# The turn of the local outputs between the two halves of the key projections

## The diff under test

In the list of bank uses, on ScalarE and on TensorE, the first item of `fill[i, 1]` comes first, then the turn `la_otr` (on ScalarE its copy), then the rest of `fill[i, 1]`. VectorE's program is as before.

```diff
@@ the order in which the two banks are taken
         uses += [("r_xtr", i - 2)] * router(i)
-        uses += fill[i, 1]
+        uses += fill[i, 1][:1]
         uses += [("la_otr", i)] * la(i)
+        uses += fill[i, 1][1:]
         uses += [("r_logit", i - 2)] * router(i)
         uses += [("la_out", i)] * la(i)
@@ ScalarE
-                def inputs(i, s, later=False):
-                    for use in fill[i, s]:
+                def inputs(i, s, later=False, part=slice(None)):
+                    for use in fill[i, s][part]:
@@
-                    inputs(i, 1)
+                    inputs(i, 1, part=slice(0, 1))
                     if la(i):
                         use = ("la_otr", i)
                         pj.wait_full(act, use)
                         nc.scalar.activation(OT[:].rearrange("p a (c q) -> p c a q", c=2 * PER),
                                              pj.bank(use)[:].rearrange("p (c a q) -> p c a q", c=2 * PER, a=2),
                                              ACT.Copy).then_inc(pj.emptied["A"], 1)
+                    inputs(i, 1, part=slice(1, None))
                     if xa(i) and queries_now:
                         exps(j, (0, 1))
@@ TensorE
-                def inputs(i, s):
-                    for use in fill[i, s]:
+                def inputs(i, s, part=slice(None)):
+                    for use in fill[i, s][part]:
@@
-                    inputs(i, 1)
+                    inputs(i, 1, slice(0, 1))
                     if la(i):
                         pe.wait_ge(lo_done.sem, lo_done.at(i, 1))
                         turn_pair(("la_otr", i), O)
+                    inputs(i, 1, slice(1, None))
                     if router(i):
                         use = ("r_logit", i - 2)
```

## What the kernel has to compute

```python
def _L0_attn_ref(hidden_states, Wq, Wk, Wv, Wo, gamma, beta):
    q = (hidden_states @ Wq.T).reshape(b, t, H, D)
    k = (hidden_states @ Wk.T).reshape(b, t, H, D)
    v = (hidden_states @ Wv.T).reshape(b, t, H, D)
    q = _feature_map(q, gamma, beta)
    k = _feature_map(k, gamma, beta)
    q = q * D ** (-0.5)
    attn = jnp.einsum('bqhd,bkhd->bhqk', q, k) ** 2
    mask = jnp.tril(jnp.ones((t, t), dtype=bool))
    attn = jnp.where(mask, attn, 0.0)
    o = jnp.einsum('bhqk,bkhd->bqhd', attn, v)
    z = jnp.sum(attn, axis=-1)
    o = o / (jnp.swapaxes(z, 1, 2)[..., None] + EPS)
    o = o.reshape(b, t, H * D)
    return o @ Wo.T
...
x = _layernorm(x + _L0_attn_ref(x, ...), axis=-1)
x = _layernorm(x + _L0_xattn_ref(x, ctx_2048, ...), axis=-1)
x = _layernorm(x + _L0_ffn_ref(x, ...), axis=-1)
```

## The kernel as it stood

| | |
|---|---|
| time, median of three | 1201.83 us |
| profiled execution's own time | 1205.47 us |
| its span | 1203.6 us |
| TensorE matmul busy | 1080.6 us (90%) |
| TensorE weight load busy | 840.3 us (70%) |
| ScalarE busy | 501.3 us (42%) |
| VectorE busy | 481.2 us (40%) |
| GpSimd busy | 443.8 us (37%) |
| TensorE waiting for `O` before a turn, 40 to 340 us | 3.6 us in 8 times |
| TensorE waiting for `OT` (L525) before a projection, same window | 2.6 us in 3 times |

### Profiler output for the unedited kernel

The page is one execution under the profiler, slowest core; times in us unless marked ns, Lnnn a source line. Parts: engine busy times, 40 slices in busy tenths (PEclk is TensorE's granted clock), DMA queues, the critical chain, the costliest instruction groups (busy, mean ns, idle before and its releaser), DMA issues. The chain is left out here.

```text
span 1203.6 us, 29092 instructions
## 1 busy us (share of the span) xinstructions
PE 1080.6 (90%) x10278; PEld 840.3 (70%) x10279; DVE 481.2 (40%) x1268; ACT 501.3 (42%) x1301; POOL 443.8 (37%) x565
## 2 busy tenths in 40 slices
PE   5878988899798999999979999989469999999997
PEld 2456666766445777777557777866349899999996
DVE  2345565755482233233345666652591000000422
ACT  0525546445432333333245666663213334333342
POOL 2023121311147877778546663321144100200433
PEclk9999999999998999999989999998779999999999
DMA  6059839031093565645281110100066655655672
GB/s 199 19 171 359 303 101 321 2 99 54 13 336 110 167 192 160 194 146 156 85 327 37 37 38 21 35 3 2 8 225 221 207 157 187 203 164 169 223 225 80
DMA packets 116522, 173.19 MB, mean 144 GB/s; under 512 B 17440, under 2 KB 94096, under 8 KB 114960
## 3 DMA queue, kind: packets, MB, share of 16 engines
q1 hardware_dynamic: 89936, 128.46, 33.1%
q0 software_dynamic: 9696, 26.75, 6.8%
q10 hardware_dynamic: 16784, 16.49, 4.1%
HBM read 105.07 MB, written 65.27 MB: 142 GB/s over the span
## 5 line engine op out<-in xcount | busy, mean ns | idle before, releaser
L2613 PE MATMUL bank<-m_XGT,m_w 128*128 128x128 f32 x1248 | 149.1, 279 | 0.0
L2613 PEld LDWEIGHTS bank<-m_XGT,m_w 128*128 128x128 f32 x1248 | 145.9, 196 | 0.9 <-issue 0.8
L2627 PE MATMUL bank<-w,m_HT 128*128 x624 | 141.0, 379 | 0.0
L2627 PEld LDWEIGHTS bank<-w,m_HT 128*128 128x128 f32 x624 | 115.7, 190 | 14.1
L2445 ACT ACTIVATE m_HT<-bank,m_b 128x128 f32<-128x128 f32 x312 | 89.2, 368 | 82.9 <-PE bank L2613 82.9
L1622 PE MATMUL bank<-m_W,m_XGT 128*128 x316 | 107.6, 463 | 0.2 <-issue 0.2
L2405 POOL DMA_INDIRECT m_GA<-ys,r_pos x32 | 31.5, 984 | 130.7 <-SPq L2360 121.6
L1479 ACT ACTIVATE m_XGT<-bank 128x256 f32<-128x256 f32 x79 | 30.3, 384 | 118.4 <-DVE m_US L1566 116.3
L1236 POOL DMA_INDIRECT GA<-ys,r_pos x64 | 64.5, 1008 | 31.1 <-issue 16.7
L1558 DVE TENSOR_TENSOR m_H<-bank,m_SG 128x176 f32<-128x176 f32 x79 | 27.0, 341 | 121.0 <-ACT m_SG L1483 121.0
L1416 POOL DMA_INDIRECT xs<-X,r_pos x64 | 63.9, 998 | 26.7 <-issue 14.5
(11 more groups left out here) (379 smaller groups left out, 2262.2 us busy)
## 6 DMA issues: line engine op xcount, KB each, us to landing
m_w<-in_m_w SPq DMA_DIRECT2D x35, 1024.0 KB, 5.3
xs<-zeros SPq DMA_DIRECT2D x1, 10112.0 KB, 34.2
ys<-zeros SPq DMA_DIRECT2D x1, 10112.0 KB, 34.5
ys<-m_US ACTq DMA_DIRECT2D x79, 128.0 KB
m_GS<-xs SPq DMA_DIRECT2D x72, 128.0 KB
w<-in_m_w SPq DMA_DIRECT2D x8, 1024.0 KB, 14.2
m_W<-in_w SPq DMA_DIRECT2D x2, 2816.0 KB, 13.1
xs<-zeros SPq DMA_DIRECT2D x1, 4992.0 KB, 20.0
```

The costliest lines, as they stand in the source:

```text
L2613: last = nc.tensor.matmul(BU[i][:, c * P:(c + 1) * P], w1[:, b, m, lo:lo + P], XGT[:, b % 2, m * P:(m + 1) * P], start=m == 0, stop=m == K ...
L2627: last = nc.tensor.matmul(BY[b % 2][:, 0:DIM], HT[:, b % 2, c, :], w2[:, bass.ds(e, 1), c, :], start=c == 0, stop=c == CH - 1)
```

## Forecast, written ahead of the run

Bound by TensorE's program order with two banks taken in rotation; 2.1 + 3.7 + 0.3 - 0.6 = 5.5 us, less half a microsecond of slack, on 1201.83 us gave 1206.8 us, range 1203.0 to 1209.5.

## Timing with the edit

Run time stayed within half a per cent, up by 0.4%.

The changed kernel took 1205.38 us (median of 23 runs, 1201.31 to 1209.63), the kernel before 1200.74 us in 23 runs beside it: ratio 1.004, 95% interval 1.0029 to 1.0052, slower by 4.6 us. The forecast was 1206.8 us, which is 5.0 us above the 1201.83 us of three runs that it started from.

The account below looks back on a forecast made before the run.

Parts of the forecast that it names:

- The rounds with own keys (2 and 4): Rounds 2 and 4: second half waits for first half's bank, output projection starts 1.05 us later; 2.1 us for both.
- The rounds with cross keys (3 and 5): Rounds 3 and 5: local outputs ready late, so the output projection starts 1.85 us later; 3.7 us for both.
- Round 1: Round 1: no router's logits, so the output projection takes the turn's bank, about 0.3 us later.
- Round 0: Round 0: the 1.41 us wait for the copy goes under the keys; some 0.6 us back, as TensorE waits for outputs.
- The slack: Behind the projection in the rounds touched: half a microsecond taken off the summed loss of 5.5 us.
- The strongest way to the other side: Second half covers the copy in all six rounds, bank free in time: 0.6 us a round back, 1198.4 us; faster 0.08.

## Afterwards

### Why the forecast of a slower kernel was right

**Main cause.** The kernel takes projections, turns and outputs through two PSUM banks in strict rotation. With the turn of the local outputs between two key halves, the second half had to use the bank of the first, and in the rounds with router's logits the output projection had to use the bank of the second half. That bank is free only after two ScalarE passes of 0.68 to 0.69 us, and TensorE stood 1.09 us before the projection in each of four rounds, where it had not waited before. Rounds 2 to 5 grew by 5.6 us (1.10, 1.70, 1.03 and 1.78 us), and 1.06 us came back in rounds 0 and 1: 4.55 us in the six rounds of the two traces, against 4.64 us between the medians (1205.38 against 1200.74 us). With turn and projection put into two other banks and the order left as changed, the kernel took 1198.34 us, with a ratio of 0.9982 (0.9961 to 1.0003) to the kernel before: the loss was gone, and rounds 2 to 5 were 7.05 us shorter than in the changed kernel. With the same two other banks but the turn behind both halves, it took 1197.66 us (ratio 0.999, 0.9971 to 1.0009), so other banks alone bring nothing that can be measured. With only the projection put ahead of the logits, so that it took the turn's bank, it took 1200.94 us, and the six rounds were 0.28 us longer than before instead of 4.55 us.

**The rounds with own keys (2 and 4)** were forecast as: the second half waits for the first half's bank, then the projection for the second half's, 1.05 us in all each. They cost 1.10 and 1.03 us. Both waits appear in the trace with the key's ScalarE pass as what ended them, and they come when the forecast said: counted from the start of round 2 in either kernel, the second half starts at 12.68 us (forecast 12.66) and the projection at 16.11 us (forecast 16.0). What the forecast did not say is that the first wait is no loss by itself: 0.92 us ahead of the logits in the kernel before became 0.85 to 0.92 us ahead of the second half, and the 1.09 us before the projection are the loss. Its own figures, with 1.43 us from a half's last matmul to its bank's release, give 0.98 us (128.15 + 1.43 - 128.60) and not 1.05. In the trace after, the release is 1.3 us behind the last matmul, and TensorE starts 0.06 to 0.15 us behind the release.

**The rounds with cross keys (3 and 5)** were forecast at 1.85 us each, as the local outputs come late there. They cost 1.70 and 1.78 us. The term is made of two waits, 1.59 us for the local outputs ahead of the turn and 1.09 us for the bank, less the waits for ScalarE's passes that had stood there before (0.84 us in round 3). It would be wrong to read the longer of the two as the main cause: with turn and projection in banks of their own, 1.58 us of waiting for the outputs remained, and the rounds were 1.17 and 1.07 us shorter than in the changed kernel. What was left is the price of the earlier turn: 0.6 us a round against the same banks with the turn behind both halves (33.59 against 32.99 and 32.98 us), 0.53 and 0.71 us against the kernel before. So in these two rounds about a third of the loss is the early turn's and the rest the bank's. With the projection ahead of the logits instead, the round was as long as before (33.06 us both), but there the logits also moved to where TensorE waited anyway.

**Round 1** was forecast at +0.3 us and came out at +0.11 us; in two other kernels with the same round 1 it was 0.10 us shorter than before (31.96 against 32.06 us), so that nothing can be told from it but that it is small. Without router's logits the projection takes the turn's bank, and it has nothing to wait for.

**Round 0** was forecast at -0.6 us and gained 1.17 us; this is the term that was mis-sized. The forecast gave back 0.6 of the 1.41 us of waiting for the copy and so left 0.8 us for waiting for the outputs, without a row for that figure. That wait was 0.45 us. From the first query projection to the output projection it is 11.80 us before (61.58 - 49.78) and 10.73 us after (62.23 - 51.50).

**The slack** of half a microsecond taken off for waits that absorb something behind the projection did not exist: in rounds 2 to 5 the projection's start moved by 1.10, 1.69, 1.12 and 1.78 us and the round's length by 1.10, 1.70, 1.03 and 1.78 us. It is by luck that this makes the total better: the forecast sum was 5.5 us and the rounds gave 4.55 us, most of the gap being round 0, and the half microsecond taken off without a row brought the forecast to 5.0 us, near the 4.64 us between the medians. The other 1.1 us between 1206.8 and 1205.38 us are the starting value, 1201.83 us of three runs where 23 gave 1200.74.

**The strongest way to the other side**, a second half that covers the copy in every round with its bank free in time, needs two more banks. With them the rounds sum to 1.29 us less than before, or by estimate 3.0 us less without the 1.7 us that a stretch at a lower clock added in its round 1. That is near the 3.6 us that six times 0.6 us would have been, but not in its manner: rounds 0, 2 and 4 gained 1.2 to 1.4 us each, and rounds 3 and 5 lost 0.5 and 0.7 us. Whether that kernel is faster than the one before is not settled by its time, since the interval reaches 1.0003, and the same banks with the old order took 1197.66 us against its 1198.34 us.

The Trainium skill, page "PSUM — Partial Sum Buffer", section "PSUM bank collisions raise a hardware error", asks for guards by bank (by bank and quadrant, in its finer form), "not by address". This case can't tell the two apart: a key half fills the 512 columns of its bank and the projection writes all of them again (two pieces of 256), so a guard by address would have held it as well. What the trace shows is that the wait needs no data passed on: the projection started 1.09 us late, behind the emptying of a key that it doesn't read. What happens without the guard no run here shows.

### What to carry to other kernels

Where buffers go round in a fixed rotation, moving one use by one place changes the bank of every use between, so write down after such a move who held each bank two places earlier and when that one is emptied. Filling a gap gains nothing if the filler takes the bank of what comes next: here the second half, put over the wait for a 0.6 us copy, put its own bank's release, 1.3 us behind its last matmul, in front of the same projection. And a longer wait in a table of waits is not yet a cost of that size: with the bank order mended the wait for the local outputs was still 4.8 us longer in total (7.1 against 2.3 us), and 1.2 us of it were lost.

### What the runs showed of the hardware

Single executions scatter by several us (1193.72 to 1205.03 us in 35 runs of the kernel before), far above the effects looked for, and much of that goes with the clock granted to TensorE: the 10 of these runs with a mean granted clock of 0.975 or more (of full speed) took 1193.72 to 1200.29 us, the 4 with 0.969 took 1202.23 to 1205.03 us. The loss of the change is not of this kind, as the mean over the listed runs is 0.973 before and after. The traces show short stretches in which the granted clock falls from 2.4 GHz towards 1.2 GHz. Some stand in all six traces (0.50 to 0.57 from 860 to 880 us), others come and go. In the profiled execution after the change (columns: window, its us, busy us of PE, PEld, DVE, ACT and POOL with instructions, granted clock, DMA share, GB/s):

```profile
262.00:264.00 2.00, 0.78 (x18) 0.62 (x19) 1.55 (x4) 1.08 (x2) 0.00 (x0) 1.00 0.40 129
264.00:266.00 2.00, 2.00 (x8) 1.71 (x7) 0.04 (x1) 0.00 (x0) 0.00 (x0) 0.70 0.29 109
266.00:268.00 2.00, 2.00 (x4) 0.89 (x3) 1.54 (x4) 0.00 (x0) 0.00 (x0) 0.50 0.00 0
```

Before this fall TensorE had stood 1.82 us in round 6, which the change doesn't touch, for a bank that ScalarE could not empty while a DMA held it up; the projections behind it took 2.63 and 2.95 us, where they took 1.97 and 1.88 us before. The six traces all have a wait near this place and three a fall behind it: behind 1.82, 1.82 and 1.86 us, but not behind 1.52, 1.54 and 2.07 us, so the wait's length alone does not decide it. In the kernel with turn and projection in two other banks such a stretch lies in round 1 (80 to 85 us, granted clock 0.71):

```profile
80.00:85.00 5.00, 4.67 (x88) 3.83 (x89) 2.90 (x6) 2.53 (x5) 0.71 (x1) 0.71 1.09 386
```

For this reason the lengths of rounds in the trace told more here than 12 runs of the whole kernel. Where two kernels have the same round and the clock is full, it repeats to 0.02 us in most cases and to 0.21 us in the worst (round 1: 32.17 and 31.96 us). In the six rounds of the two main traces there is no stretch at a lower clock.
